# Expert rows written plainly to two places per node and merged afterwards, in a graph layer with routed experts

### What does this kernel compute?

```python
# graph layer, on the layer norm of x
msg = feat[src]
agg = segment_sum(msg, dst, num_segments=n)
deg = segment_sum(ones_like(dst), dst, num_segments=n)
x = x + feat @ W_self + (agg / maximum(deg, 1)[:, None]) @ W_neigh + b      # this is x1
# experts, on the layer norm of x1
xn = layernorm(x) * gamma + beta
top_vals, top_idx = top_k(xn @ Wr + br, 2)
w = softmax(top_vals)                       # w_full: its values at the two chosen experts
for e in range(8):
    h = gelu(xn @ W1[e] + b1[e])
    y = y + (h @ W2[e] + b2[e]) * w_full[..., e, None]
x = x + y
```

### What was edited?

Each row carries, in place of its node number, one of two row numbers of a new table `node_rows` (2 x node + choice). Expert results are written there by a plain indirect transfer instead of being accumulated into `out`. x1 stays in `agg` on the chip, which has room as blocks are finished. A block is then merged: its pair rows (256 KB) are loaded, the two halves are added, x1 is added, and the sum is stored to `out`. Some merges are placed in the steps (`MERGE_CLAIMS`: after the lists of blocks 36, 40 and 46), with both additions on VectorE; the rest come behind the steps, with the first addition on GpSimd and the second on VectorE, three of them beside each expert of the last block. No early block goes through all experts any more: blocks 0, 3, 6 and 9 go to the lists, which start at block 4 instead of 8. The last block's five later expert weights are loaded from ScalarE's queue. Padding rows of unused list places are spread over 16 tiles.

```diff
-XR = 10
+XR = 9
-DENSE_BLOCKS = (0, 3, 6, 9)
+DENSE_BLOCKS = ()
+MERGE_CLAIMS = ((36, 12), (40, 16), (46, 20))
+MERGE_BUFFERS = 5
-FIRST_LIST = 8
+FIRST_LIST = 4
...
+    merges = []
+    at = 0
+    for n, upto in (*MERGE_CLAIMS, (NB - 2, NB - 2)):
+        c = [n for n, _ in lists].index(n)
+        at = max(at, tile_at["add"][lists[c][1] - 1] + 4)
+        for m in range(len(merges) and merges[-1][0] + 1, upto + 1):
+            if m not in DENSE_BLOCKS:
+                merges.append((m, c, at if c < len(lists) - 1 and at < NG else None))
+                at += 2
...
+    node_rows = nc.dram_tensor("node_rows", [2 * NP + 3 * P, D], F32, kind="Internal").ap()
...
+        def x1_of(S, n):
+            return agg[:, NB - 1 - n, 0:D] if S.planned else agg[:, bass.ds(n, 1), 0:D].rearrange("p o d -> p (o d)")
...
-            def store_x1(S, n, b):
-                s = S.slot(n, XF)
-                hold(S.x1_set, n + 1)
-                sp.dma_start(nodes(out, b), xf[s][:, :]).then_inc(S.x1_out[s], 16)
+            def load_pair(i):
+                n, c, at = merges[i]
+                k = merge_buffer[i]
+                if k >= 2:
+                    sp.wait_ge(summed, NG)
+                out_sem, base = merge_out[k]
+                sp.wait_ge(out_sem, base + 16 * merge_use[i])
+                tiles_put(hold, main, lists[c][1])
+                b = NB - 1 - n
+                in_sem, _ = merge_in[k]
+                sp.dma_start(merge_b[k], node_rows[2 * P * b:2 * P * (b + 1), :].rearrange("(p c) d -> p (c d)", c=2)).then_inc(in_sem, 16)
+
+            def store_merged(i):
+                k = merge_buffer[i]
+                sp.wait_ge(merged, i + 1)
+                out_sem, _ = merge_out[k]
+                sp.dma_start(nodes(out, NB - 1 - merges[i][0]), merge_b[k][:, 0:D]).then_inc(out_sem, 16)
...
-            for e in range(NE):
+            for e in range(XW):
                 load_w1(e)
+            for i in range(STAGE_MERGES, len(merges) + 3):
+                if i < len(merges):
+                    load_pair(i)
+                if i >= STAGE_MERGES + 3:
+                    store_merged(i - 3)
...
-            def add_rows(S, j):
-                hold(S.y_added, 16 * j)
+            def put_rows(S, j):
+                if S.planned:
+                    tiles_put(hold, S, max(j - 1, 0))
+                else:
+                    hold(S.y_put[0], 16 * j)
                 hold(S.y_set, j + 1)
-                pool.indirect_dma_start(out, bass.IndirectOffsetOnAxis(row[S.slot(j, XR)][:, D + 1:R].bitcast(I32), 0),
-                                        y_out[S.slot(j, XY)][:, :], None, compute_op=ALU.add).then_inc(S.y_added, 16)
+                pool.indirect_dma_start(node_rows, bass.IndirectOffsetOnAxis(row[S.slot(j, XR)][:, D + 1:R].bitcast(I32), 0),
+                                        y_out[S.slot(j, XY)][:, :], None).then_inc(S.y_put[S.slot(j, 2)], 16)
+
+            def add_pair(i):
+                k = merge_buffer[i]
+                in_sem, base = merge_in[k]
+                pool.wait_ge(in_sem, base + 16 * (merge_use[i] + 1))
+                pool.tensor_tensor(merge_b[k][:, 0:D], merge_b[k][:, 0:D], merge_b[k][:, D:2 * D], ALU.add).then_inc(halved, 1)
...
+            def add_x1(i):
+                m = merge_b[merge_buffer[i]][:, 0:D]
+                dve.wait_ge(halved, i + 1)
+                dve.tensor_tensor(m, m, x1_of(main, merges[i][0]), ALU.add).then_inc(merged, 1)
...
                 for e in dense_in(t - 1):
                     dense_sum(e)
+                    for i in merges_beside(e):
+                        add_x1(i)
...
+                for i in merges_in(t):
+                    add_pair(i)
+                    add_x1(i)
```

More of the change, by code:

```diff
@@ L22 @@
 XP = 6
-XR = 10
+XR = 9
 XW = 3
 XY = 6
-CONSTS = 18
+CONSTS = 20
+EMPTY = 16
 RAW = 4
-DENSE_BLOCKS = (0, 3, 6, 9)
+DENSE_BLOCKS = ()
 DENSE_GAP = (1.25, 2.4)
-FIRST_LIST = 8
+MERGE_CLAIMS = ((36, 12), (40, 16), (46, 20))
+MERGE_BUFFERS = 5
+FIRST_LIST = 4
 LIST_STEP = 4
@@ L112, in plan @@
     tile_at["add"] = [max(tile_at["add"][:j + 1]) for j in range(len(tight))]
-    return done_at, block_at, dense_at, lists, tile_at, list_of, order
+    merges = []
[7 more added lines that the diff above has]
+                at += 2
+    return done_at, block_at, dense_at, lists, tile_at, list_of, order, merges
 def build(nc, x, src, dst, w_self, w_neigh, b_gnn, gamma, beta, w_r, b_r, w1, b1, w2, b2, out):
@@ L129, in build @@
     assert first_of[-1] == NB and NG % GS == 0 and NJ_ALL <= P and DK == 2 and NE == 8
-    done_at, block_at, dense_at, lists, tile_at, list_of, order = plan(NB, NG, NE)
+    done_at, block_at, dense_at, lists, tile_at, list_of, order, merges = plan(NB, NG, NE)
     NJ = len(list_of)
@@ L133, in build @@
     UNITS = EARLY + NJ
+    merge_buffer = [i % 2 if at is not None else i % MERGE_BUFFERS for i, (n, c, at) in enumerate(merges)]
+    merge_use = [merge_buffer[:i].count(merge_buffer[i]) for i in range(len(merges))]
+    STAGE_MERGES = len([at for n, c, at in merges if at is not None])
     unit_of_tile = [order.index((True, j)) for j in range(NJ)]
@@ L261, in build @@
         two_shares = sb("two_shares", [P, 2])
-        acc = [dst_i[:, a * D:(a + 1) * D].bitcast(F32) for a in range(2)]
-        dense_t = dst_i[:, 2 * D:2 * D + DK * P].bitcast(F32).rearrange("p (k t) -> p k t", k=DK)
+        dense_t = dst_i[:, 0:DK * P].bitcast(F32).rearrange("p (k t) -> p k t", k=DK)
         assert 2 * D + DK * P <= NT
+        pair = sb("pair", [P, 2 * D])
+        ring_flat = ring[:, :, :].rearrange("p a b -> p (a b)")
+        merge_b = [dst_i[:, DK * P:DK * P + 2 * D].bitcast(F32), pair[:, :]]
+        merge_b += [ring_flat[:, k * 2 * D:(k + 1) * 2 * D] for k in range(MERGE_BUFFERS - 2)]
+        snap = sb("snap", [1, len(MERGE_CLAIMS), NE])
+        late = sb("late", [1, len(MERGE_CLAIMS) + 1])
         row = [sb(f"row{s}", [P, R]) for s in range(XR)]
@@ L366, in build @@
             sem(n) for n in ("d_hidden", "d_biased", "d_gelu", "d_result", "d_sum", "d_share", "d_out"))
+        halved, merged = sem("halved"), sem("merged")
+        merge_sems = [(s, 16) for s in x_in] + [(sem(f"merge_out{k}"), 0) for k in range(2 * MERGE_BUFFERS - len(x_in))]
+        merge_in, merge_out = merge_sems[:MERGE_BUFFERS], merge_sems[MERGE_BUFFERS:]
         LAST = NB - 1
@@ L385, in early_in, with merges_in, merges_beside, tiles_put @@
             return [u for u in range(EARLY) if dense_at[step][u] - ahead == t]
-        def stores_of(slot, n):
-            return len([m for m in range(n + 1) if m % XF == slot and m not in DENSE_BLOCKS])
+        def merges_in(t, ahead=0):
+            return [i for i in range(STAGE_MERGES) if merges[i][2] - ahead == t]
+        def merges_beside(e):
+            return range(STAGE_MERGES + 3 * e, min(STAGE_MERGES + 3 * (e + 1), len(merges)))
+        def tiles_put(hold, S, count):
+            if S.planned:
+                for k in range(2):
+                    hold(S.y_put[k], 16 * ((count + 1 - k) // 2))
+            else:
+                hold(S.y_put[0], 16 * count)
+        def x1_of(S, n):
+            return agg[:, NB - 1 - n, 0:D] if S.planned else agg[:, bass.ds(n, 1), 0:D].rearrange("p o d -> p (o d)")
         def dense_in(t):
@@ L452, in close_lists @@
                     ends = load_values(mybir.EngineType.SP, end_i[0:1, e0:e0 + 4], NE * CAP - P, **unchecked)
-                    for end in ends:
-                        sp.dma_start(rows_tab[bass.ds(end, P), :], empty_row[:, :]).then_inc(S.ends_out, 16)
+                    for e, end in enumerate(ends):
+                        sp.dma_start(rows_tab[bass.ds(end, P), :], empty_row[:, e % 2, :]).then_inc(S.ends_out, 16)
                 sp.wait_ge(S.ends_out, 16 * NE)
@@ L494, in _ @@
                     sp.dma_start(b2_sb[:, :, :], b2.broadcast_to([P, NE * D]).rearrange("p (e d) -> p e d", e=NE)).then_inc(b_in, 16)
-                for n in routed_in(t, "store"):
-                    store_x1(main, n, NB - 1 - n)
+                if 2 * HK + 2 <= t < 2 * HK + 2 + EMPTY:
+                    i = t - (2 * HK + 2)
+                    sp.dma_start(rows_tab[NE * CAP + i * P:NE * CAP + (i + 1) * P, :], empty_row[:, i % 2 * 2, :]).then_inc(trash_out, 16)
+                for i in merges_in(t, -1):
+                    store_merged(i)
+                for i in merges_in(t, 2):
+                    load_pair(i)
                 for n in blocks_in(t, "turn", 2):
@@ L511, in _ @@
                     if c > seen:
+                        if c == len(lists) - 1:
+                            sp.wait_ge(trash_out, 16 * (EMPTY + 1))
                         all_placed(main, lists[c][0])
@@ L517, in _ @@
                     load_rows(main, j)
-            for e in range(NE):
+            for e in range(XW):
                 load_w1(e)
+            for i in range(STAGE_MERGES, len(merges) + 3):
+                if i < len(merges):
```

(106 more changed lines are left out.)

54 lines of the change are left out of this document (20 added, 34 removed).

### What did one profiled run look like?

One profiled execution on the slowest core, in us unless ns is written; L12 is line 12 of the kernel. 1 busy time (PEld: TensorE's weight loads), 2 busy tenths in 40 slices (PEclk: granted clock), 3 DMA queues, 4 the chain that ended last, 5 costly groups with the idle time before them and its releaser, 6 DMA issues.

```text
span 1390.5 us, 21109 instructions
## 1 busy us (share of the span) xinstructions
PE 1103.3 (79%) x6086; PEld 966.0 (69%) x6087; DVE 803.1 (58%) x2598; ACT 424.5 (31%) x794; POOL 1025.8 (74%) x1040
## 2 busy tenths in 40 slices
PE   0369999999969778777776977977787889788888
PEld 0258888989858566666665766866676677677777
DVE  6956766776756546646546555655665456443444
ACT  5502323233324223423333332322332324121222
POOL 6577777777777777777777777777777767777751
PEclk9989999999989989989888888988999889999999
DMA  9877666666465465655656565655656566586763
GB/s 335 251 227 222 192 186 188 184 212 218 139 179 174 136 178 165 198 144 153 193 146 191 149 188 149 190 152 155 189 152 178 148 181 187 160 221 186 187 166 93
DMA packets 149747, 251.81 MB, mean 181 GB/s; under 512 B 25088, under 2 KB 86784, under 8 KB 149504
## 3 DMA queue, kind: packets, MB, share of 16 engines
q0 software_dynamic: 55536, 126.90, 34.6%
q1 hardware_dynamic: 90832, 120.25, 27.2%
q10 hardware_dynamic: 3264, 3.28, 0.7%
HBM read 212.09 MB, written 38.24 MB: 180 GB/s over the span
## 4 chain that ended last, share of the span: by engine, by line
POOL 38%; PE 35%; issue 16%; DVE 6%; DMA 3%; ACT 1%; DVEq 0%; POOLq 0%; SPq 0%; ACTq 0%
POOL ring L584 28%; PE bank L828 10%; PE bank L904 9%; POOL out L606 6%; PE bank L930 5%; POOL expert_rows L592 5%; PE bank L938 4%; DMA out<-inside,row 1%; PE bank L816 1%; PE bank L857 1%; ACT heap L689 1%; PE bank L859 1%; PE bank L954 1%; DMA heap<-in_x 1%; PE bank L965 1%
## 5 line engine op out<-in xcount | busy, mean ns | idle before, releaser
L584 POOL DMA_INDIRECT ring<-feature_table,src_sb x768 | 749.4, 976 | 246.7 <-issue 229.4
L828 PE MATMUL bank<-ring,onehot 128*128 128x257 f32 x1568 | 441.0, 431 | 254.4 <-issue 196.9
L828 PEld LDWEIGHTS bank<-ring,onehot 128*128 128x128 f32 x1568 | 328.2, 215 | 329.3 <-issue 263.3
L1177 DVE SCALAR_TENSOR_TENSOR agg<-bank,in_first,agg 128x257 f32 x196 | 94.6, 482 | 260.5 <-PE bank L828 199.3
L904 PE MATMUL bank<-row_t,heap 128*128 128x128 f32 x1520 | 193.6, 283 | 0.0
L1294 DVE TENSOR_TENSOR heap<-bank,b_sb 128x512 f32<-128x512 f32 x127 | 87.6, 690 | 177.2 <-PE bank L904 131.7
L904 PEld LDWEIGHTS bank<-row_t,heap 128*128 128x128 f32 x1520 | 187.8, 201 | 0.4
L930 PE MATMUL bank<-heap 128*128 x760 | 184.3, 386 | 4.3 <-DVE y_out L1303 2.3
L744 ACT ACTIVATE row_t<-bank,gb_sb 128x128 f32<-128x128 f32 x190 | 76.6, 454 | 324.7 <-PE bank L816 322.7
L751 ACT ACTIVATE heap<-heap 128x512 f32<-128x512 f32 x127 | 80.0, 630 | 303.4 <-DVE heap L1294 303.3
L930 PEld LDWEIGHTS bank<-heap 128*128 128x128 f32 x760 | 140.8, 193 | 21.6 <-issue 4.9
(11 more groups left out here) (162 smaller groups left out, 1219.0 us busy)
## 6 DMA issues: line engine op xcount, KB each, us to landing
heap<-in_w SPq DMA_DIRECT2D x270, 256.0 KB, 3.7
ring<-feature_table,src_sb POOLq DMA_INDIRECT x768, 3.0
row<-expert_rows SPq DMA_DIRECT2D x95, 129.0 KB, 4.1
xf<-in_x SPq DMA_DIRECT2D x49, 128.0 KB, 3.4
ff<-feature_table SPq DMA_DIRECT2D x49, 128.0 KB, 3.8
out<-xf SPq DMA_DIRECT2D x45, 128.0 KB, 1.7
feature_table<-heap SPq DMA_DIRECT2D x6, 896.0 KB, 5.8
heap<-in_w SPq DMA_DIRECT2D x4, 1024.0 KB, 5.8
```

Of the source, the lines that this page charges most:

```text
L584: pool.indirect_dma_start(ring[:, q * GT + i, 0:D], None, x if t < RAW else table, bass.IndirectOffsetOnAxis(src_sb[:, k:k + 1], 0)).then_ ...
L828: last = pe.matmul(bank[t % 2][:, 0:D + 1], onehot[:, q, i, :], ring[:, q * GT + i, :], start=(i == 0), stop=(i == GT - 1))
L1177: last = dve.scalar_tensor_tensor(out=a, in0=bank[t % 2][:, 0:D + 1], scalar=mask[:, g:g + 1], in1=a, op0=ALU.mult, op1=ALU.add)
```

### What were the times without the change?

| | before |
|---|---|
| median of 3 runs | 1397.99 us |
| the profiled execution: its own time | 1392.3 us |
| span in the profile | 1390.5 us |
| TensorE, matmuls | 1103.3 us busy (79%) |
| TensorE, weight loads | 966.0 us (69%) |
| GpSimd | 1025.8 us (74%) |
| VectorE | 803.1 us (58%) |
| ScalarE | 424.5 us (31%) |
| chain that ended last | GpSimd 38%, TensorE 35%, issue 16%, VectorE 6%, DMA 3% |
| mean granted clock of TensorE | 0.919 |

### What was predicted before the run?

The prediction took GpSimd's pace to bound the kernel up to the last gather: 1398 us, less 35 us in the steps, plus 20 us in the tail, gives 1383 us, 8 times in 10 between 1356 and 1416 us.

### Did it help?

Run time went up by 0.91%.

The changed kernel takes 1407.0 us in the median (1404.4 to 1412.2, 10 runs) against 1394.4 us for the kernel before (1390.8 to 1398.3, 10 runs): a ratio of 1.0091, with a 95% interval from 1.0073 to 1.0109.

A forecast was written before the change was run, and what follows sets the result against it.

The forecast's parts named there:

- GpSimd's pace sets the steps, and plain stores shorten them: Between about 100 and 1333 us GpSimd sets the pace; 95 accumulating stores, 183 us, become 103 plain ones, 137 us.
- The forecast gain: Steps up to the last gather: GpSimd saves about 35 us, after 11 us for 8 extra stores into the expert rows.
- accumulating stores wait longer only after the last gather: GpSimd's stores: the longer waits between accumulating stores lie after the last gather, where nothing hangs on them.
- The early blocks' move: Steps: four blocks into the lists add 8 result stores and 8 expert-row stores (11 us), freeing TensorE, which isn't the limit.
- The tail grows by 20 us: From last gather to end: 57 us become about 78 us, as 27 or more blocks are merged there.
- The forecast of 78 us: Tail: some 30 us to the last plain store, 42 us for 27 blocks, about 6 us for the first passage.
- The pace is that of the transfers, 250 GB/s: Merges in the tail: 0.38 MB a block at 250 GB/s, 1.6 us a block.
- the turns of five buffers: Rival for the tail's merges: 3 us a block instead of 1.6, 38 us more, 1421 us; slower overall given 0.22.
- 27 x 0.38 MB at 250 GB/s: Merges in the tail: reading and writing 27 blocks was put at 42 us.
- VectorE got 60 additions, not 96: VectorE's load: the prediction gave it some 96 additions at 55% busy.

### Why was the prediction wrong?

The main cause: the blocks merged after the last store of expert results cost more than the steps before gained. With the 36 merges behind the steps left out, the changed kernel took 1354.9 us in place of 1407.0, that is 52.1 us, while the steps had gained 41.8 us; the kernel before takes 1394.4. Below, the steps are the time up to the start of the last gather, and the tail is the time from there to the end.

- **GpSimd's pace sets the steps, and plain stores shorten them.** Right. The stores took 1.01 us in place of 1.63, and the last gather started at 1291.5 us in place of 1333.2. The forecast gain was 35 us, the measured one 41.8. The prediction held that accumulating stores wait longer only after the last gather. But they had to land one by one, plain ones may overlap by two, and the idle time before the stores in the steps, beyond 0.30 us each, fell from 7.1 to 2.9 us. The gathers with their idle time took 4.4 us less, for a reason that no run separates. Against this, 8 of the 95 stores, and 8 of the 103, lie behind the last gather, so that the forecast counted some 5 us too much. With the accumulation alone taken out of the kernel before, and the order kept, the last gather came 50.6 us earlier; with all of the change but the early blocks' move, so with overlap too, 59.4 us (1333.2 - 1273.9, the starts of the last gathers).
- **The early blocks' move costs GpSimd 16 issues, 8 stores into the expert rows and 8 of results, 21 us.** Right in kind: with the four blocks put back through all experts, the last gather came 17.6 us sooner. But the prediction netted this into the gain of 35 us, and its tail had no term for four more blocks to merge, 8.0 us. In all this part costs 26.5 us (1407.0 against 1380.5) and frees only TensorE's time, which nothing waited for: TensorE was busy for 94 of the 100 us from 100 us on, then for 70, while GpSimd was busy for 76 us of them in either kernel.
- **The tail grows by 20 us, since 27 blocks are merged at 1.6 us each, at the transfers' rate.** This step failed. The tail grew by 55.4 us, from 57.3 to 112.7. The forecast of 78 us was made of 30 us to the last plain store, 42 us for 27 blocks and 6 us for the passage of one block. The first was right, with 28.7 us. From the first merge to the last it took 73.9 us in place of 42. The count was 36, since only 12 merges found a place in the steps: 9 more at 1.6 us are 14 us. The pace was 2.05 us: 0.5 us more for 31 blocks are 15 us. And 27 was the number that has to wait for the last store; the nine others could have been done earlier and were not. Four were added up right behind the last store, as GpSimd's program has them there. The fifth came 10 us later, after 7.8 us in which GpSimd had nothing to add, because VectorE's program has these additions behind the first expert of the last block, and SyncE's program has the fifth load behind the first store. With each store issued 5 blocks behind its load, six blocks were added up before that wait. Last, 10.1 us passed from the last merge's start to the end.
- **The pace is that of the transfers, 250 GB/s.** This is the term that failed by its mechanism. With five buffers the transfers ran at 218 GB/s with the DMA engines 76% busy; with eight buffers and nothing else changed they ran at 289 GB/s, 90% busy, a block took 1.54 us and the kernel 1391.1 us, 15.9 us less. So 1.6 us a block was a fair price for the transfers, but the five buffers didn't let them reach it. The wait was for a merged block's store to land, 3.2 to 3.6 us in the chain that ended last, before its buffer could be loaded again. The prediction named the turns of five buffers as the strongest way to the other side, with 3 us a block; the mechanism was the true one, the size between the two. The Trainium skill, "DMA: Bandwidth & Descriptors", in the section "Anatomy of one DMA — SWDGE (gpsimd) path", puts a fixed cost of about 2 us on a transfer issued from GpSimd and most of it on the confirmation that the write has landed. The stores here are issued from SyncE. The last one of the kernel before, 128 KB with hardly another transfer beside it, landed 1.7 us after its issue, which agrees; in this tail it was 3.4 us in the median. No run separates confirmation from waiting behind other transfers.

Two slips in the prediction's working change little: 27 x 0.38 MB at 250 GB/s are 41 us, not 42, and VectorE got 60 additions, not 96, since GpSimd made 36 of them.

The sum, then: -59.4 us for stores that are plain and overlap, +17.6 us for the early blocks in the steps, +55.4 us for the tail, together +13.6 us between the profiled spans; the medians differ by 12.6 us.

What fills the end stands in the trace. The last merge's store was issued at 1395.4 us, the last block's at 1395.7, and transfers had stopped by 1399 us, but the span ends at 1404.2. Each engine closes its program with a DRAIN, and GpSimd's is long. These lines are of line 174 of the changed kernel (engine, instruction, ns, start in us):

```profile
L174 POOLq DRAIN  x1: 8644/8644/8644, 1395.3 to 1395.3; - x1
...
L174 SPq DRAIN  x1: 7/7/7, 1399.4 to 1399.4; - x1
L174 SPq EVENT_SEMAPHORE  x1: 17/17/17, 1404.1 to 1404.1; - x1
```

and this is the same instruction in the kernel before:

```profile
L156 POOLq DRAIN  x1: 8021/8021/8021, 1372.0 to 1372.0; - x1
```

It starts when GpSimd's own work is done. In the kernel before that was 18 us before the end, and other work hid it. In the changed kernel GpSimd makes the first addition of the last merge, so the 8.64 us begin only at 1395.3 us. They end at 1403.9 us, 4.5 us after SyncE's DRAIN at 1399.4 us, the last of the others. With 8 buffers it is the same: the DRAIN starts at 1380.2 us and the span ends at 1389.1. Without the merges behind the steps it starts at 1324.3 us and is hidden. What GpSimd does in these 8.64 us no record shows, and no run put the last additions on VectorE alone.

### What carries over to other kernels?

Work taken off the engine that sets the pace is won only if its replacement fits beside that pace: a merge that needs all results can't, so count the blocks left after the last result and multiply by the pace that the buffers allow, if it is slower than bytes over bandwidth. Here a store is issued 3 blocks behind its load, so its landing and the issues around it, 3.9 us, fall on 5 - 3 = 2 blocks: 1.95 us a block, and 2.05 measured. Give such a stretch enough buffers that transfers, not landings, set its rate. In no engine's program should its first steps stand behind work that they don't need, and GpSimd should not be the last to work if its closing DRAIN is as long as here; neither was tried here by itself. A part of a change that relieves an engine which nothing waits for, at the expense of the one that sets the pace, should be tried apart: here undoing it turned 0.9% slower into 0.9% faster.

### What did the runs show of the hardware?

- An indirect store of 128 rows of 256 floats holds GpSimd for 1.01 us, the accumulating one for 1.63 us. 0.30 us lie between two issues in either case.
- Loads of 256 KB and stores of 128 KB, mixed, reached 289 GB/s on one core with 8 buffers, the DMA engines 90% busy, and 218 GB/s with 5 buffers.
- The last store of the kernel before, 128 KB with hardly another transfer beside it, landed 1.7 us after its issue. In the tail of the changed kernel a store of this size took 3.4 us in the median.
- GpSimd's DRAIN at the end of the program took 8.0 us in the kernel before and 8.64 us in the changed kernel; those of VectorE and SyncE took 0.06 us or less.
- The same addition of 128 x 256 floats took 0.72 us on GpSimd and 0.42 us on VectorE.
- In the stretch from 100 to 200 us TensorE's mean granted clock was 0.97 of 2.4 GHz in the kernel before, where it was busy for 94 us, and 0.81 in the changed kernel, where it was busy for 70 us: a mean between the levels of 1.2 and 2.4 GHz. It cost nothing, since GpSimd set the pace (76 us busy in both).
